# Third pass of a graph layer kernel: high and low matrix products paired under one stationary block

## The diff under test

In `products` of the third pass, the wait for the low parts moves ahead of the first product of the slot, and the two loops become one: for every block and side, the stationary block `sh` takes the high and then the low part of the matrix, and `sl` takes the high part after them. The number of products is the same.

```diff
                 pe.wait_ge(hi3, p * SLOTS + (q + 1))
+                pe.wait_ge(lo3, p * SLOTS + (q + 1))
                 operands = [(A3[par][g], ((x1h, x1l), (vh, vl))[g]) for g in sides]
                 for t in range(BLK):
                     k, h = BLK * PIECES[q] + t, mh[:, BLK * (q % 2) + t, :]
+                    l = ml[:, BLK * (q % 2) + t, :]
                     for bank, (sh, sl) in operands:
                         pe.matmul(ps[:, bank, :], sh[:, k, :], h, start=(q == 0 and t == 0), stop=False)
-                        pe.matmul(ps[:, bank, :], sl[:, k, :], h, start=False, stop=False)
-                pe.wait_ge(lo3, p * SLOTS + (q + 1))
-                for t in range(BLK):
-                    k, l = BLK * PIECES[q] + t, ml[:, BLK * (q % 2) + t, :]
-                    for bank, (sh, sl) in operands:
-                        last = pe.matmul(ps[:, bank, :], sh[:, k, :], l, start=False,
+                        pe.matmul(ps[:, bank, :], sh[:, k, :], l, start=False, stop=False)
+                        last = pe.matmul(ps[:, bank, :], sl[:, k, :], h, start=False,
                                          stop=(q == SLOTS - 1 and t == BLK - 1))
                 if 0 in sides:
                     last.then_inc(used3, 1)
```

## The program it belongs to

```python
def _cxin_conv(x, a, eps, W, b):
    ax = a @ x
    h = ax + (1.0 + eps[0]) * ax
    for i in range(L):
        h = jax.nn.relu(h @ W[i].T + b[i])
    return h
out1 = _cxin_conv(x1, G1, eps1, W1, b1)      # G1 = G2 = adj
out2 = _cxin_conv(x2, G2, eps2, W2, b2)
merged = jnp.concatenate((out1, out2), axis=1)
return merged @ Wm.T + bm
```

## The kernel as it stood

| what | value |
|---|---|
| time, median of 3 runs | 1125.09 us (1123.43 to 1125.43) |
| span of the profiled execution | 1119.7 us |
| mean granted TensorE clock | 0.930 |
| PE matmul busy | 963.1 us, 86%, 3580 matmuls |
| PE weight loads busy | 672.9 us, 60%, 3580 loads |
| DVE / ACT / POOL busy | 71% / 54% / 30% |
| chain of waits, share by engine | PE 39%, issue 28%, POOL 21%, DVE 5%, ACT 3% |

### One profiled run, no edit

How to read it: one execution, slowest core, us unless ns; L and a number is a source line. 1 busy time by engine, 2 the same in 40 slices (tenths; PEclk the granted TensorE clock), 3 DMA queues, 4 the chain that set the end, 5 groups by cost and what they waited for, 6 DMA issues and landing times.

```text
span 1119.7 us, 12433 instructions
## 1 busy us (share of the span) xinstructions
PE 963.1 (86%) x3580; PEld 672.9 (60%) x3580; DVE 789.9 (71%) x997; ACT 602.5 (54%) x662; POOL 330.8 (30%) x375
## 2 busy tenths in 40 slices
PE   4989797887979579777787776799999999999996
PEld 1545354454545367556565555677787878777774
DVE  1896685958759487667576678787777777786861
ACT  4869586585856445655556554443434344343433
POOL 3052323413233242566545666200000000011001
PEclk8999898988989789888898888899999999999998
DMA  9995564645650065777787778999979788987900
GB/s 268 372 359 185 160 203 146 234 144 176 204 170 0 12 221 189 254 252 239 252 285 245 253 166 166 203 214 211 217 148 195 163 173 177 178 170 150 206 1 19
DMA packets 235224, 212.18 MB, mean 190 GB/s; under 512 B 8033, under 2 KB 173537, under 8 KB 235185
## 3 DMA queue, kind: packets, MB, share of 16 engines
q1 hardware_dynamic: 224000, 205.55, 69.6%
q10 hardware_dynamic: 10640, 5.31, 1.8%
q0 software_dynamic: 544, 0.86, 0.4%
HBM read 207.49 MB, written 4.19 MB: 189 GB/s over the span
## 4 chain that ended last, share of the span: by engine, by line
PE 39%; issue 28%; POOL 21%; DVE 5%; ACT 3%; SPq 2%; DMA 1%; POOLq 1%; ACTq 0%; DVEq 0%
PE ps L1163 10%; PE ps L1164 10%; PE ps L1169 10%; PE ps L1193 4%; POOL ln L649 3%; POOL ln L646 3%; POOL ml L926 2%; POOL t L666 2%; POOL ln L659 2%; POOL ln L647 2%; PE ps L1200 1%; POOL t L669 1%; POOL ln L661 1%; SPq L424 1%; ACT z L939 1%
## 5 line engine op out<-in xcount | busy, mean ns | idle before, releaser
L562 PE MATMUL ps<-ring,xs 128*128 128x512 f32 x512 | 241.3, 625 | 15.0 <-DMA ring<-in_adj_dram 15.0
L1259 ACT ACTIVATE mh<-ring 128x2048 fp32r<-128x2048 f32 x64 | 122.5, 1914 | 199.7 <-PE ps L1169 198.9
L926 DVE TENSOR_TENSOR ml<-ring,mh 128x1024 fp32r<-128x1024 f32 x112 | 160.9, 1488 | 80.3 <-ACT mh L958 75.7
L1342 DVE TENSOR_TENSOR ml<-ring,mh 128x2048 fp32r<-128x2048 f32 x64 | 148.8, 2325 | 88.8 <-ACT mh L1259 88.8
L562 PEld LDWEIGHTS ps<-ring,xs 128*128 128x128 f32 x512 | 101.5, 203 | 129.9 <-issue 112.1
L958 ACT ACTIVATE mh<-ring 128x1024 fp32r<-128x1024 f32 x128 | 132.1, 1054 | 67.4 <-PE ps L1128 55.0
L1335 DVE STREAM_TRANSPOSE ring<-ring 128x2048 f32<-128x2048 f32 x64 | 147.7, 2307 | 10.9 <-DMA ring<-in_adj_dram 4.7
L620 ACT ACTIVATE junk_a<-ring,nbig 128x2048 int8<-128x2048 f32 x64 | 128.0, 2000 | 11.8 <-DMA ring<-in_adj_dram 7.2
L1123 PE MATMUL ps<-mh,vh 128*128 128x512 f32 x256 | 112.2, 438 | 21.0 <-ACT mh L958 21.0
L1128 PE MATMUL ps<-ml,vh 128*128 128x512 f32 x256 | 93.1, 448 | 40.5 <-POOL ml L926 29.8
L646 POOL TENSOR_TENSOR ln<-mv,lnc 128x4 f32<-128x4 f32 x32 | 35.4, 1107 | 306.1 <-DVE mv L696 306.1
(11 more groups left out here) (158 smaller groups left out, 1362.2 us busy)
## 6 DMA issues: line engine op xcount, KB each, us to landing
ring<-in_adj_dram SPq DMA_DIRECT2D x120, 1024.0 KB, 5.8
ring<-in_adj_dram SPq DMA_DIRECT2D x256, 256.0 KB, 5.2
xp<-in_x_dram SPq DMA_DIRECT2D x16, 256.0 KB, 8.8
xs<-in_x_dram SPq DMA_DIRECT2D x8, 256.0 KB, 10.3
x_rows<-z ACTq DMA_DIRECT2D x8, 256.0 KB, 6.6
self<-in_L_gnn_x_dram SPq DMA_DIRECT2D x16, 128.0 KB, 6.3
ring<-x_rows SPq DMA_DIRECT2D x8, 256.0 KB, 4.6
xp<-x_rows SPq DMA_DIRECT2D x8, 256.0 KB, 6.3
```

Source lines behind the costliest of these rows:

```text
L562: last = pe.matmul(ps[:, par, :], xs[:, k, :], ring[:, q, b * PANEL:(b + 1) * PANEL], start=(k == 0), stop=False, skip_group_check=True)
L926: eng.tensor_tensor(half_of(ml, h), ring[:, h // 2, (h % 2) * HALF:(h % 2 + 1) * HALF], half_of(mh, h).bitcast(FP32), ALU.subtract).then_i ...
L1259: act.activation(pieces(mh, q), turned_slot(q), ACT.Copy).then_inc(hi3, 1)
L1342: dve.tensor_tensor(pieces(ml, q), turned_slot(q), pieces(mh, q).bitcast(FP32), ALU.subtract).then_inc(lo3, 1)
```

## Timing with the edit

The kernel now needs 0.87% more time.

The changed kernel takes 1134.61 us (median of 4 runs, 1133.41 to 1135.56), against 1125.14 us (4 runs) before: 9.5 us slower, a ratio of 1.0087 with a 95% interval of 1.0073 to 1.0101.

The account below looks back on a forecast made before the run. TensorE alone was taken to set the time after the third pass's first panel. Stalls of 3.1 + 1.8 + 1.8 = 6.7 us, taken as 5.5 with no gain from spacing, gave 1130.6 us, between 1125 and 1134.

Parts of the forecast that it names:

- The later panels lose nothing to the wait.: Later panels of the third pass: the earlier wait for low parts is free, with 1.0 us of slack at slot 7.
- A repeated stationary block saves nothing.: Third pass: each product keeps its own load, no gain; the opposite case gave 9.7 us back, 1120.9 us; faster: chance 0.14.
- Three stalls in the first panel, of 3.1, 1.8 and 1.8 us: Third pass, third, sixth and seventh slots: late low parts lose 6.7 us; first two slots' losses vanish in 6.31 us idle.
- I take 5.5, as some of it may overlap other waits.: First panel of the third pass: the 6.7 us sum of stalls was lowered to 5.5 us for possible overlap.
- A stall costs its own length.: First panel of the third pass: unstated assumption; only the stall lengths, 6.7 us, were summed, with no term for the clock.
- The same spacing of products.: Third pass after its first panel: products stay about 0.234 us apart, as before the change, with no gain.

## Afterwards

### Why the prediction found the place of the loss but not its size

The change makes the kernel 9.5 us slower (1125.14 to 1134.61 us), mainly because it moves the wait for the low parts ahead of each slot's first product, and in the first panel of the third pass those low parts are late: that panel takes 8.5 us more (68.87 to 77.37 us). With the wait alone moved, and the order of products left as it was, the kernel took 1132.5 us against 1125.66 for the kernel before beside it, and the first panel 8.83 us more.

- *The later panels lose nothing to the wait.* Right. In the slot read there, the last of a later panel, the low parts still end 1.07 us ahead of the first product (902.52 and 903.59), no wait for low parts shows in any later panel, and with the wait alone moved the stretch from the first MLP product to the last merge took 361.66 us, to the hundredth as before.
- *A repeated stationary block saves nothing.* Right. There are 3580 loads for 3580 matmuls in both kernels, and the second product of a pair has its 0.19 us load in the shadow of the product ahead of it. The Trainium skill, "TensorE: Matmul & The Clock Gate", section "Step-by-step: what each phase is for", says that the next weights load while the present matmul runs; the trace agrees, as the load of the second product starts with the first, at 900.11, and ends before it.
- *Three stalls in the first panel, of 3.1, 1.8 and 1.8 us, that add up, while those of the first two slots vanish.* Right. The third, sixth and seventh slots fell behind by 3.3, 1.9 and 1.8 us, 7.0 together. With the old order put back for these three groups of twelve products alone, the first panel was 1.4 us over that of the kernel before, not 8.5, although the first two slots still stalled for 6.75 and 1.70 us. The seventh slot's 1.8 us was an estimate from the sixth; the chain that it assumed is in the changed kernel's trace, where DVE stood idle for 3.56 us until the high parts were there before it made these low parts.
- *"I take 5.5, as some of it may overlap other waits."* Wrong. This is the first step that failed: the rows gave 6.7 us, nothing overlapped, and the cut of 1.2 us had no row behind it.
- *A stall costs its own length.* Wrong, and not put into words: a term of the sum was missing. After the stall at the seventh slot the granted clock fell from 1.00 to 0.57, and for about eight products the starts stood 0.43 us apart in place of 0.23. That is 1.5 us. With the 1.84 us of idle time filled by eight products whose output is not used, the clock stayed at 1.00, and from the seventh slot's first product to the first MLP product it took 16.72 us in place of 18.26. The Trainium skill, "TensorE: Matmul & The Clock Gate", section "What's actually happening", describes the slow clock as the default that activity lifts; the traces agree, with 0.57 behind the idle stretch and 1.00 behind the filled one, though 1.76 us of idle time before the sixth slot left the clock at 1.00.
- *The same spacing of products.* Nearly right, but it was worth 1.1 us. In the later panels products start 232.7 ns apart on average, 231.9 before (means over the single products of the timeline); times 24 products, 8 slots and 7 panels, 0.8 ns is 1.1 us. All four kernels with the paired order there took 362.80 or 362.81 us from the first MLP product to the last merge product, and both with the old order, the kernel before and the one with the wait alone moved, took 361.66. So the order causes it, not the wait; which feature of the order does (the repeated block, the bank that stays the same for three products, the sequence of operands) was not tried.

7.0 + 1.5 + 1.1 makes 9.6 us, the measured loss. The forecast of 1130.6 us, with 5.5 us and a top of 1134 us, left out the last two and shaved the first. It fell some 4 us short: 1.2 us by the cut, 0.3 us as the stalls came to 7.0 and not 6.7 us, and 1.5 and 1.1 us by the two terms that it did not have. With the whole 6.7 us it would still have been 2.8 us short.

### What to carry to other kernels

A wait moved to the head of a group is free only where its signal already comes ahead of that head: read this stage by stage, since one panel of eight decided here. Where the rows give a sum of stalls and the engine has no idle time behind them, keep the whole sum. A stall on TensorE can also cost the clock that it leaves behind (here 1.5 us after a stall of 1.84 us, nothing after one of 1.76 us), and reordering products to repeat a stationary block was no gain here, where each product loads it anyway in the shadow of the one before.

### What was not expected of the hardware

Two stalls of nearly one length had different ends. After 1.76 us of idle time before 731.53 us the clock stayed at 1.00; after 1.84 us before 741.88 us, ten microseconds later, it fell to 0.57. The kernel with only the wait moved showed the same: 1.00 behind a stall of 1.76 us at the sixth slot, and products 0.43 us apart behind its last stall of 1.84 us. Filling the last stall was enough to keep the clock; whether removing the one before instead would have done as well was not tried.

That the 1.84 us stall came soon after another need not be the reason. The second slot of the same panel, some ten microseconds after a stall of 6.7 us in the first, had a stall whose length differed from kernel to kernel. After 1.67 us (the changed kernel) and 1.70 us (the one with three groups of products in the old order) the clock was 1.00 over the 3.6 us from the stall's end. After 2.90 us (only the wait moved) and 2.79 us (the last stall filled) it was 0.59 and 0.60 over 3.2 us. In each of these comparisons the longer stall lost the clock, but 1.76 and 1.84 us lie close together, and what decides is left open.
